# Depthwise convolutions over pairs of chunks with channels packed in 128 lanes, in two of five stages

### What does this kernel compute?

```python
# layer 0, after LayerNorm and the 1x1 qkv projection
qkv = conv2d(conv2d(x1, w_qkv), w_dw, padding=1, groups=3 * c)   # depthwise 3x3
q, k, v = jnp.split(qkv, 3, axis=1)
...
out = conv2d(jnp.einsum('bhcd,bhdn->bhcn', attn, v).reshape(b, c, h, w), w_proj)
x3 = (x1 + out).reshape(b, c, hw).transpose(0, 2, 1)
y = gelu(layernorm(x3, g2, b2) @ w_fc1.T + b_fc1)
y = gelu(y @ w_fc2.T + b_fc2)
gate = sigmoid(conv2d(y4, w_sa, b_sa, padding=1))                # y4: y as an image; 3x3, one output channel
x4 = x3 + y * gate
# layer 1
xc, z = jnp.split(jnp.einsum('dc,bchw->bdhw', in_proj_w, ln(x4)), 2, axis=1)
xc = silu(depthwise3x3(xc, conv_w) + conv_b)
dts, Bv, Cv = split(x_proj_w @ xc)                               # then four selective scans, norm, gate by silu(z), out_proj
```

### What does the change do?

In both stages a convolution now handles a pair of chunks. Channels 0 to 127 fill 128 lanes, with 8 rows (1,024 elements); channels 128 to 191 fill lanes 0 to 63 for the first chunk and lanes 64 to 127 for the second, with 4 rows (512 elements). Each tap is two operations, one of each kind. The matrix multiplications that read the results contract over 128 and 64 channels, where they did over 96 and 96; their number stays. The accumulators take three PSUM banks, so the MLP of the b_ stage keeps two buffers for three, and the c_ stage has one statistics buffer for two; both stages reorder the engines' work. In the b_ stage the taps of the two halves are stored apart, by 6 transfers a chunk for 1 (and the c_ stage adds them, with 1 load for 3). In the c_ stage all nine taps are VectorE's, ScalarE's ninth tap and GpSimd's add go, the pipeline is 9 steps deeper than the chunks and not 5, and the last, lagging row is convolved by itself.

```diff
-        raw = [sb(f"raw{p}", [P, 2, ROWS + 2, WW + 2]) for p in range(2)]
-        v = [sb(f"v{p}", [P, 2, ROWS, WW]) for p in range(2)]
+        wv = sb("wv", [LO, 2, 9])
+        raw_lo = [sb(f"raw_lo{p}", [LO, 2 * ROWS + 2, WW + 2]) for p in range(2)]
+        raw_hi = [sb(f"raw_hi{p}", [2 * HI, ROWS + 2, WW + 2]) for p in range(2)]
+        v_lo = [sb(f"v_lo{p}", [LO, 2 * ROWS, WW]) for p in range(2)]
+        v_hi = [sb(f"v_hi{p}", [2 * HI, ROWS, WW]) for p in range(2)]
...
-        acc_ps = [ps(f"acc_ps{h}", [P, ROWS, WW]) for h in range(2)]
-        mlp_ps = [ps(f"mlp_ps{i}", [128, NPX]) for i in range(3)]
-        y_ps = mlp_ps[0][0:P, :]
-        h_ps = [mlp_ps[1], mlp_ps[2], mlp_ps[1]]
-        taps_ps = mlp_ps[2][0:9, :]
+        acc_lo = ps("acc_lo", [LO, 2 * ROWS, WW])
+        acc_hi = ps("acc_hi", [2 * HI, ROWS, WW])
+        mlp_ps = [ps(f"mlp_ps{i}", [128, NPX]) for i in range(2)]
+        y_ps = [mlp_ps[h][0:P, :] for h in range(2)]
+        h_ps = [mlp_ps[1], mlp_ps[0], mlp_ps[0]]
+        taps_ps = mlp_ps[1][0:2 * TAP_ROWS, :]
...
-            def conv(k, lo, hi):
-
-                if not k.is_real:
+            def conv(m, lo, hi):
+
+                if m >= CHUNKS // 2:
                     return
-                for t in range(lo, hi):
-                    dy, dx = TAPS[t]
-                    for h in range(2):
-                        window = raw[k.p][:, h, dy:dy + ROWS, dx:dx + WW]
-                        w = wdw[:, 4 + h, t:t + 1]
-                        if k.q or t:
-                            dve.wait_ge(conv_seq, k.q * VTAPS + 2 * (t - 1) + h + 1)
-                        if t == 0:
-                            dve.wait_ge(xv_loaded[k.p], (k.pairs + 1) * IN_DMAS * DMA)
-                            ins = nc.vector.tensor_scalar(acc_ps[h][:], window, w, None, ALU.mult)
-                        else:
-                            if t == 8 and k.q >= 2:
-                                dve.wait_ge(o_ready, k.q - 1)
-                            ins = nc.vector.scalar_tensor_tensor(v[k.p][:, h] if t == 8 else acc_ps[h][:], window, w,
-                                                                 acc_ps[h][:], ALU.mult, ALU.add)
-                        ins.then_inc(conv_seq, 1)
+                for i in range(lo, hi):
+                    (dy, dx), t, high = TAPS[i // 2], i // 2, i % 2
+                    raw, acc, v = ((raw_lo, acc_lo, v_lo), (raw_hi, acc_hi, v_hi))[high]
+                    window = raw[m % 2][:, dy:dy + (ROWS if high else 2 * ROWS), dx:dx + WW]
+                    w = wv[:, high, t:t + 1]
+                    if m or t:
+                        dve.wait_ge(conv_seq, m * VTAPS + i - 1)
+                    if t == 0:
+                        dve.wait_ge(raw_loaded[m % 2], (m // 2 + 1) * RAW_DMAS * DMA)
+                        ins = nc.vector.tensor_scalar(acc[:], window, w, None, ALU.mult)
+                    else:
+                        if t == 8 and m >= 2:
+                            dve.wait_ge(o_ready, 2 * m - 2)
+                        ins = nc.vector.scalar_tensor_tensor(v[m % 2][:] if t == 8 else acc[:], window, w,
+                                                             acc[:], ALU.mult, ALU.add)
+                    ins.then_inc(conv_seq, 1)
...
             def step(k):
+                ahead, half = k.q // 2 + 1, k.q % 2 * (VTAPS // 2)
                 if k.is_first:
-                    conv(k, 0, 9)
+                    conv(0, 0, VTAPS)
+                if k.back(5).is_real:
+                    copy_taps(k.back(5))
                 if k.back(1).is_real:
                     center(k.back(1))
-                if k.back(5).is_real:
-                    copy_taps(k.back(5))
-                conv(k.back(-1), 0, 4)
+                conv(ahead, half, half + 8)
                 if k.is_real:
                     add_x1(k)
-                conv(k.back(-1), 4, 6)
                 if k.back(1).is_real:
                     normalize(k.back(1))
-                conv(k.back(-1), 6, 9)
+                conv(ahead, half + 8, half + 9)
...
             def fc1(k, t):
                 pe.wait_ge(xg_ready, k.q + 1)
-                if t == 1:
-                    pe.wait_ge(taps_copied, k.q - 2) if k.q >= 3 else None
+                if t == 0:
+                    if k.q >= 3:
+                        pe.wait_ge(taps_copied, k.q - 2)
+                    elif k.q == 2:
+                        pe.wait_ge(y_gelu, 2)
+                    elif k.q == 1:
+                        pe.wait_ge(h_gelu, 1)
+                elif t == 1:
+                    if k.q:
+                        pe.wait_ge(y_gelu, k.q * 2 - 1)
                 else:
-                    pe.wait_ge(h_gelu, k.q * 3 + (1 if t == 2 else 0))
+                    pe.wait_ge(h_gelu, k.q * 3 + 2)
...
-            def attend(k):
-
-                pe.wait_ge(mt_loaded, (k.b + 1) * DMA)
-
-                pe.wait_ge(conv_seq, (k.q + 1) * VTAPS)
-                pe.wait_ge(x2_ready, k.q)
-                for o in range(2):
-                    for h in range(2):
-                        last = nc.tensor.matmul(o_ps[:, o], mt[:, h, P * o:P * o + P], v[k.p][:, h].rearrange("p r w -> p (r w)"),
-                                                start=(h == 0), stop=(h == 1))
-                last.then_inc(o_ready, 1)
+            def attend(k, o):
+
+                m, g = divmod(k.q, 2)
+                if o == 0:
+                    pe.wait_ge(mt_loaded, MT_DMAS * DMA)
+                    pe.wait_ge(conv_seq, (m + 1) * VTAPS)
+                    pe.wait_ge(x2_ready, k.q)
+                to, lanes = slice(P * o, P * o + P), slice(HI * g, HI * (g + 1))
+                nc.tensor.matmul(o_ps[:, o], mt_lo[:, to], v_lo[m % 2][:, g * ROWS:(g + 1) * ROWS].rearrange("p r w -> p (r w)"),
+                                 start=True, stop=False)
+                last = nc.tensor.matmul(o_ps[:, o], mt_hi[lanes, to], v_hi[m % 2][lanes].rearrange("p r w -> p (r w)"),
+                                        start=False, stop=True)
+                if o == 1:
+                    last.then_inc(o_ready, 1)
...
             def fc2(k, h):
 
-                pe.wait_ge(h_split, k.q * 3 + 3)
-                pe.wait_ge(y_gelu, k.q * 2 + h)
+                if h == 0:
+                    pe.wait_ge(h_split, k.q * 3 + 3)
+                elif k.q + 1 < TOTAL:
+                    pe.wait_ge(h_gelu, k.q * 3 + 4)
+                else:
+                    pe.wait_ge(taps_copied, k.q - 1)
                 for t in range(3):
                     for n, (w, x) in enumerate(((w2_high, hid_high), (w2_high, hid_low), (w2_low, hid_high))):
-                        last = nc.tensor.matmul(y_ps, w[:, t, P * h:P * h + P], x[k.p][:, t],
+                        last = nc.tensor.matmul(y_ps[h], w[:, t, P * h:P * h + P], x[k.p][:, t],
                                                 start=(t == 0 and n == 0), stop=(t == 2 and n == 2))
                 last.then_inc(y_ready, 1)
 
             def gate_taps(k):
 
-                if k.q:
+                if k.q + 1 < TOTAL:
+                    pe.wait_ge(y_gelu, k.q * 2 + 4)
+                else:
                     pe.wait_ge(taps_copied, k.q)
-                pe.wait_ge(h_gelu, min(k.q + 2, TOTAL - 1) * 3 + 2)
                 for h in range(2):
-                    pe.wait_ge(y_gelu, k.q * 2 + h + 1)
-                    last = nc.tensor.matmul(taps_ps, wsa[:, h], y[k.p][:, h], start=(h == 0), stop=(h == 1))
+                    last = nc.tensor.matmul(taps_ps[TAP_ROWS * h:TAP_ROWS * (h + 1)], wsa[:, h], y[k.p][:, h], start=True, stop=True)
                 last.then_inc(taps_ready, 1)
 
             def step(k):
-                late, old = k.back(3), k.back(2)
+                late, old, now = k.back(3), k.back(2), k.back(1)
+                if now.is_real:
+                    mean(now)
+                if k.is_real:
+                    attend(k, 0)
                 if late.is_real:
                     fc2(late, 0)
-                if k.is_real:
-                    attend(k)
                 if old.is_real:
                     fc1(old, 0)
-                if k.back(1).is_real:
-                    variance(k.back(1))
-                if old.is_real:
                     fc1(old, 1)
+                if now.is_real:
+                    variance(now)
+                if k.is_real:
+                    attend(k, 1)
                 if late.is_real:
                     fc2(late, 1)
                 if old.is_real:
                     fc1(old, 2)
-                if k.is_real:
-                    mean(k)
...
-        prod = [sb(f"prod{p}", [P, 2, ROWS, WW]) for p in range(2)]
         log_var = sb("log_var", [P, NPX])
-        raw = [sb(f"raw{p}", [P, 2, ROWS + 2, WW + 2]) for p in range(2)]
-        zeros = sb("zeros", [P, WW])
-        acc = [sb(f"acc{p}", [P, 2, ROWS, WW]) for p in range(2)]
+        raw_lo = [sb(f"raw_lo{p}", [LO, PAIR + 2, WW + 2]) for p in range(2)]
```

(198 more changed lines are left out.)

288 lines of the change are left out of this document (146 added, 142 removed).

### What does the profiler show before the change?

How to read it: one execution, slowest core, us unless ns; L and a number is a source line. 1 busy time by engine, 2 the same in 40 slices (tenths; PEclk the granted TensorE clock), 3 DMA queues, 4 the chain that set the end, 5 groups by cost and what they waited for, 6 DMA issues and landing times. The chain is left out here.

```text
span 3134.5 us, 33043 instructions; the slowest of 8 cores (3122.0 to 3134.5 us)
## 1 busy us (share of the span) xinstructions
PE 2506.5 (80%) x7872; PEld 1160.6 (37%) x7872; DVE 2752.3 (88%) x3240; ACT 2407.0 (77%) x3384; POOL 2301.4 (73%) x1573
## 2 busy tenths in 40 slices
PE   6999998379999996887774888877788777777868
PEld 3544454244544552222221222333213344444322
DVE  5899998699999953999995998999889899999968
ACT  4999998156666664998885889888788899999833
POOL 5899998145455554898984676799759999999953
PEclk9999999589999997998885999999989899999989
DMA  3222221234434424564434561000731233332247
GB/s 104 68 76 76 76 76 46 62 83 112 108 99 115 102 63 108 150 172 138 123 97 97 76 70 45 13 15 14 178 98 40 77 88 89 88 90 69 73 126 215
DMA packets 208991, 283.13 MB, mean 90 GB/s; under 512 B 46237, under 2 KB 96029, under 8 KB 206658
## 3 DMA queue, kind: packets, MB, share of 16 engines
q1 hardware_dynamic: 208802, 281.01, 34.7%
HBM read 175.33 MB, written 105.61 MB: 90 GB/s over the span
## 5 line engine op out<-in xcount | busy, mean ns | idle before, releaser
L2222 POOL TENSOR_TENSOR d_hc<-d_h,d_hc 128x512 f32<-128x512 f32 (+2 forms) x384 | 625.0, 1630 | 143.9 <-DVE d_h L2285 109.6
L2285 DVE TENSOR_TENSOR_SCAN d_h<-d_da,d_h,d_b_ps 128x512 f32<-128x512 f32 x495 | 610.9, 1267 | 10.9 <-issue 4.2
L2498 PE MATMUL d_y_ps<-d_hc,d_ident 128*128 128x256 f32 (+1 forms) x1280 | 492.1, 511 | 73.7 <-POOL d_hc L2222 72.9
L2353 ACT ACTIVATE d_da<-d_dt,d_zero,d_a 128x512 f32<-128x512 f32 x512 | 382.3, 804 | 0.4
L299 POOL TENSOR_TENSOR a_qk<-a_qk,a_prod 128x512 f32<-128x512 f32 x264 | 336.3, 1274 | 51.7 <-ACT a_prod L530 32.6
L2267 DVE TENSOR_TENSOR d_b_ps<-d_b_ps,d_du 128x1024 f32<-128x1024 f32 (+1 forms) x272 | 311.6, 1146 | 29.2 <-POOL d_du L2197 16.6
L2498 PEld LDWEIGHTS d_y_ps<-d_hc,d_ident 128*128 128x128 f32 x1280 | 244.0, 205 | 229.7 <-issue 132.3
L956 POOL TENSOR_TENSOR b_hid_low<-b_hid,b_hid_high 128x512 fp32r<-128x512 f32 x96 | 122.5, 1276 | 263.6 <-ACT b_hid L1075 263.5
L349 DVE SCALAR_TENSOR_TENSOR a_acc_ps<-a_raw,a_wdw,a_acc_ps 128x512 f32<-128x512 f32 x462 | 309.6, 746 | 0.0
L644 PE MATMUL a_qkv_ps<-a_x,a_wqkv 96*128 96x512 f32 (+1 forms) x640 | 307.7, 605 | 0.1
L1036 DVE SCALAR_TENSOR_TENSOR b_acc_ps<-b_raw,b_wdw,b_acc_ps 96x512 f32<-96x512 f32 x448 | 302.5, 740 | 0.0
(11 more groups left out here) (235 smaller groups left out, 5519.7 us busy)
## 6 DMA issues: line engine op xcount, KB each, us to landing
d_bt<-dts_turned SPq DMA_DIRECT2D x64, 512.0 KB, 5.0
b_raw<-v SPq DMA_DIRECT2D x64, 288.0 KB, 6.0
a_x_in<-in_x SPq DMA_DIRECT2D x32, 384.0 KB, 3.7
x<-a_x SPq DMA_DIRECT2D x32, 384.0 KB, 3.0
v<-a_v_raw SPq DMA_DIRECT2D x32, 384.0 KB, 4.2
b_x<-x SPq DMA_DIRECT2D x32, 384.0 KB, 5.1
x<-b_x SPq DMA_DIRECT2D x32, 384.0 KB, 3.1
y<-b_y SPq DMA_DIRECT2D x32, 384.0 KB, 3.0
```

Of the source, the lines that this page charges most:

```text
L2222: nc.gpsimd.tensor_tensor(c, states, c, ALU.mult).then_inc(hc_ready, 1)
L2285: nc.vector.tensor_tensor_scan(x.run(h[x.p][:, n]), x.run(da_of(x, n)), x.run(bt_of(x)[:, n - x.by_dve] if by_pool else b_ps[:, n]), initi ...
L2353: nc.scalar.activation(da_of(x, n), dt[x.n % DT_DEPTH][:], ACT.Exp, scale=a[:, x.tile, o:o + 1], bias=zero[:, 0:1]).then_inc(da_ready, 1)
L2498: last = nc.tensor.matmul(out, ident[:], hc_of(x)[:, state], start=(state == 0 and not (x.o and x.columns)), stop=(state == STATES - 1))
```

### How fast was the old version?

| what | value |
|---|---|
| time before, median of 3 | 3139.51 us (3136.24 to 3247.07) |
| profiled execution, time | 3136.28 us |
| its span, slowest core | 3134.5 us (cores 3122.0 to 3134.5) |
| granted TensorE clock, dies 0 and 1 | 0.923, 0.923 |
| VectorE / TensorE / ScalarE / GpSimd busy in the span | 88% / 80% / 77% / 73% |
| b_ stage, first to last start of its convolution's first tap | 599.3 to 1121.0 us |
| c_ stage, the same | 1239.0 to 1664.7 us |

### What did the forecast say?

The prediction took TensorE to bound the attention and MLP stage, and VectorE, with TensorE close, the gate and input projection stage; 3139 - 26 - 52 = 3061 us, range 3025 to 3105.

### What happened to the run time?

The kernel now needs 1.6% less time.

| what | before | after |
|---|---|---|
| time, median | 3138.95 us | 3087.32 us (3084.56 to 3091.98) |
| ratio of the times, 95% interval | | 0.984 (0.9821 to 0.9859) |
| span, slowest core | 3134.5 us | 3087.9 us (cores 3063.2 to 3087.9) |
| granted TensorE clock, core 1 | 0.920 | 0.912 |
| attention and MLP stage, its first transfer to the next stage's | 586.1 to 1191.9 us | 585.2 to 1144.7 us |

The kernel is about 51 us faster.

What follows compares the result with a forecast made beforehand.

Steps and rivals of the forecast that it cites:

- the first term: Attention and MLP stage: about 31 us gained from shorter steps, less 5 us for the first convolution, so 26 us.
- the second: Gate and input projection stage: 54 us from shorter steps, plus 8, less 10 for fill and drain, so 52 us.
- The outcome given the best chance: Whole kernel: faster by over 2%, chance 0.66, against 0.30 for within 2% and 0.04 for slower.
- VectorE's cost: Convolution in both stages: 1.2 us per operation of 1,024 elements, 0.665 per 512; attention and MLP pair 16.8 us, before 23.9.
- the next limit: Attention and MLP stage: TensorE bounds the step at 15.6 us, 15.8 with waits on two MLP buffers, where it was 16.8.
- the first convolution, a whole pair: Attention and MLP stage: the first convolution covers two chunks and takes back 5 us of the gain.
- TensorE at 11.0 us a step in the gate and input projection stage: First half of that stage: TensorE asks for 80% of 13.3 to 13.7 us, 11.0 us a step.
- VectorE's 11.1: Gate and input projection stage: VectorE's floor per step after the change, 11.1 us, where a step took 13.3.
- that the second half falls to 11.6 us a step: Gate and input projection stage: all steps fall from 13.3 to 11.6 us, as VectorE and TensorE are both close.
- The strongest case for a smaller gain: Both stages: chained waits leave steps of 16.5 and 12.6 us, about 3110 us; within 2% had chance 0.30.

### Why was the prediction right on the time and wrong on where it comes from?

The forecast was 3061 us, with a range of 3025 to 3105; the kernel took 3087.3 us. Its two terms were 26 us from the attention and MLP stage and 52 us from the gate and input projection stage. Measured, they are about 46 and 4. That the time lies in the range is in part luck: the first term was 20 us too small and the second 48 too large, and with the second error alone the sum would have been 3109 us, outside. The outcome given the best chance, faster by over 2% (0.66), did not come; the kernel is 1.6% faster.

A step below is the work on one chunk of 512 pixels, and the granted clock is the share of TensorE's 2.4 GHz that it was given. The halves of the gate and input projection stage are the steps before and after the place where the order of its work changes.

**The main cause of the outcome.** The packing cut VectorE's convolution in both stages, but only in the attention and MLP stage did the time follow: its step fell from 16.9 to 15.2 us, because VectorE there was the limit by a little and TensorE, now busy in 200 of 200 us, became it. With this stage alone changed the kernel took 3089.2 us, the whole gain. In the gate and input projection stage TensorE took over as well: in the first half at full clock, busy 12.0 of the 12.6 us of a step, and in the second half with much of its work at half its clock, where the steps stayed at 13.4 us in the mean. Three added matrix multiplications a step, which kept the clock up, brought 29 us back.

**Right: VectorE's cost.** The forecast took 1.2 us for an operation of 1,024 elements and 0.665 for one of 512. In the trace after, two successive operations of both kinds start 1.85 us apart (at 1301.08 and 1302.93 us), where the forecast has 1.87, and the records themselves are 1.28 and 0.74 us.

**Right in kind, too small: the attention and MLP stage.** TensorE was named as the next limit at 15.6 us a step, with 15.8 assumed for waits on two MLP buffers instead of three. The waits did not come (TensorE is never idle from 680 to 1080 us), and the steady step is 15.35 us. The 31 steps gave 31 x (16.9 - 15.2) = 53 us where the forecast had 31, and the first convolution, a whole pair, took back 4.5 where it had 5. With four of nine taps left out, which left VectorE busy for 118 of 200 us, the step stayed the same, so it is TensorE's. Two things moved TensorE's own work, both unforeseen. The attention's eight records, now over 128 and 64 channels, are issued in 1.97 us for each four (901.80 to 903.77 us), 3.9 us a step, some 0.5 more than the eight of before at 0.43 each. Against that the gate's taps, which go to lanes 0 to 8 and 32 to 40 now, take 1.05 us for their four records, where the four of before took 1.88.

**Wrong: TensorE at 11.0 us a step in the gate and input projection stage.** That was 80% of 13.7, from a window (1360 to 1480 us) that straddles the place where the stage's order changes and a third of its work on TensorE ends. In 1260 to 1380 us, all first half, TensorE was already busy for 103.6 of 120 us: 0.863 x 13.7 = 11.8 us a step. So the floor lay above VectorE's 11.1 from the start. The measured mean step of the first half is 12.6 us, not 11.6, over 11 steady steps 11 us lost. TensorE's busy time is 12.0 us of it, and the other 0.6 are short waits, half for GpSimd's sum of squares and half for ScalarE's activation of the convolved pair. With VectorE relieved by four of the nine taps it did not move.

**Wrong: that the second half falls to 11.6 us a step, near VectorE's 11.1.** The forecast compared busy times and did not ask what VectorE's shorter step does to TensorE's clock, though before the change the second half already showed a granted clock of 0.82 (1480 to 1600 us). After a wait of 3.96 us for the sum of squares TensorE goes on at half the clock. At that clock its work takes about 14.8 us of a step of 16.4, where it takes 8.7 of one of 11.0 at the full clock, and VectorE waits for the mean, 3.5 us in the step looked at. The clock then rises and falls again, the second time after waits none of which was longer than 1.87 us. The 14 steps last from 11.0 to 18.0 us, 13.4 in the mean. Before, the clock fell too, but VectorE took 13.4 us whatever TensorE did. Three matrix multiplications added to each step, in that wait, took the clock from 0.76 to 1.00, the steps from a mean of 13.4 to one of 11.5 us and the kernel from 3087.3 to 3057.9 us. The same three added with the convolution of before took the clock from 0.81 to 0.98 and gave 3091.6 us for 3089.2, nothing. So the low clock costs some 29 us, and only since the packing. The Trainium skill, TensorE: Matmul & The Clock Gate, Part 1 (What's actually happening), says that "the default state is throttled, and activity releases the throttle"; the trace agrees, 1.10 us for the variance before that idle stretch and 2.02 after it.

**The strongest case for a smaller gain** was a chain of waits from the shared statistics buffer, the two MLP buffers and the new order, with steps of 16.5 and 12.6 us and 3110 us in all. The first stage shows none of it: TensorE does not wait. The 12.6 us came true in the first half of the second stage, where TensorE waits for 0.6 us of each step. What the shared statistics buffer has to do with that stays open: giving the mean a buffer of its own, and accumulating the 64 channels in SBUF to make room for it, took 3112.2 us, but it lengthened VectorE's operations and so tells nothing of the buffer. In the second half the buffer is not what holds the steps: with it still shared they are 11.4 us once the clock is full.

**Where the 48 us missing in that stage went:** 29 to the clock (shown), 11 to the first half (the step measured; shown not to be VectorE's; by the trace four tenths of it are TensorE's work above 11.6 us a step, the rest its waits). The remaining 8 were not isolated. Candidates are the first six steps, which took 81.6 us where they took 77.5 and six of 11.6 would have taken 69.6, and the stretch from the last centering to the first softplus of the scans, 74.0 us where it was 70.2.

### What carries over to other kernels?

Before shortening the engine that sets a stage, read the busy time and the granted clock of the runner-up in a window that holds only one order of work, and price it at the clock that it will have: here TensorE's clock fell while it had slack, 0.83 before and 0.76 after, and that mattered once it became the limit. Where TensorE idles for some microseconds in each step and the step then waits for it, a few matrix multiplications whose result is overwritten are a cheap trial; where another engine is full, as VectorE was with the convolution of before, they give nothing. A change over several stages is best forecast, and tested, stage by stage: here one stage gave nearly all of the gain, 46 us, and the other gave 4 where 52 were forecast.

### What did the runs show of the hardware?

- Two products written to different groups of 32 lanes of a bank took less time than two accumulated in one place. Before, the gate's taps were 9 lanes wide and both halves accumulated in the same place; after, each half has its own group. Whole-stage rows, count x and busy us:

```profile
L1192 PE MATMUL b_mlp_ps<-b_y,b_wsa 96*9 96x512 f32 x128 | 60.1, 591 | 5.5 <-issue 1.0 <-DVE b_taps L1044 0.8
```

```profile
L1211 PE MATMUL b_mlp_ps<-b_y,b_wsa 96*32 96x512 f32 x128 | 33.7, 605 | 3.4 <-ACT b_y L1109 2.7 <-DVE b_taps L1049 0.8
```

  The same 128 records of 0.6 us take 33.7 us for 60.1, so they overlap. The place, the width of the weights and the accumulation changed together, and no run tells them apart. The Trainium skill, TensorE: Matmul & The Clock Gate, Part 3 (The mechanism), describes products at different tile positions that run at the same time in one array; the rows agree, with a factor of 1.8 for two.
- A VectorE operation with its input and its accumulator in SBUF took longer beside GpSimd: 2.86 us for 0.74 behind a GpSimd operation of 2.34 us that reads SBUF too, while the accumulator in PSUM shows no such case (at most 753 ns in 112 records). The Trainium skill, SBUF — State Buffer, Who interferes with whom, states that a VectorE instruction with two SBUF inputs contends with a GpSimd instruction that reads SBUF, and that their shared port pair is an exclusive lock; the two durations agree.
